# Sum fold, tile quantisation and one exponential moved between the rounds of an attention kernel

**Profiler page.** How to read it: one execution, slowest core, us unless ns; L and a number is a source line. 1 busy time by engine, 2 the same in 40 slices (tenths; PEclk the granted TensorE clock), 3 DMA queues, 4 the chain that set the end, 5 groups by cost and what they waited for, 6 DMA issues and landing times.

```text
span 1439.4 us, 26849 instructions
## 1 busy us (share of the span) xinstructions
PE 1324.5 (92%) x9694; PEld 742.6 (52%) x9694; DVE 1088.1 (76%) x2216; ACT 1007.3 (70%) x1319; POOL 1206.8 (84%) x567
## 2 busy tenths in 40 slices
PE   8999899988999999997999989998899999999898
PEld 5555445545554444554555544554454455555378
DVE  7778778876887878776778777887688777787624
ACT  5677777765777777775677777776676877777582
POOL 3789888986888888987898888998688899989946
PEclk9999999999999999999999999999999999999999
DMA  2111111211111211121221121121112111111474
GB/s 79 32 40 54 54 61 54 63 54 39 54 62 40 62 55 56 59 62 32 62 60 51 44 60 55 41 61 62 31 54 62 32 41 47 47 46 26 163 259 134
DMA packets 110656, 88.19 MB, mean 61 GB/s; under 512 B 70462, under 2 KB 84542, under 8 KB 110524
## 3 DMA queue, kind: packets, MB, share of 16 engines
q1 hardware_dynamic: 110524, 86.48, 19.8%
HBM read 70.19 MB, written 16.25 MB: 60 GB/s over the span
## 4 chain that ended last, share of the span: by engine, by line
POOL 29%; PE 22%; DVE 19%; issue 16%; ACT 11%; POOLq 0%; ACTq 0%; DVEq 0%
POOL prob_sum L1081 28%; DVE probs L1274 8%; DVE att L1225 7%; PE scores L615 7%; PE acc L710 4%; ACT probs L923 4%; ACT att L909 2%; PE extra L496 2%; PE peaks L598 2%; PE peaks L576 2%; ACT extra L850 2%; PE scores L790 2%; PE scores L622 1%; DVE extra L1170 1%; DVE quant_tmp L1171 1%
## 5 line engine op out<-in xcount | busy, mean ns | idle before, releaser
L1081 POOL TENSOR_TENSOR prob_sum<-prob_sum,probs 128x1024 f32<-128x1024 f32 x384 | 918.5, 2392 | 122.1 <-ACT probs L923 87.4
L1274 DVE TENSOR_TENSOR probs<-scores,max_rep 128x1024 f32<-128x1024 f32 x348 | 423.6, 1218 | 101.6 <-PE scores L615 76.1
L710 PE MATMUL acc<-probs,vals 128*64 128x512 f32 x2048 | 494.7, 604 | 0.0
L923 ACT ACTIVATE probs<-probs 128x1024 f32<-128x1024 f32 x348 | 368.6, 1061 | 143.0 <-DVE probs L1274 142.8
L1225 DVE CUSTOM_DVE_ANT_0 att<-peaks,att 128x512 f32<-128x512 f32 x492 | 318.5, 684 | 38.2 <-PE peaks L576 38.2
L909 ACT ACTIVATE att<-peaks 128x1024 f32<-128x1024 f32 x246 | 251.2, 1021 | 83.5 <-PE peaks L598 83.2
L615 PE MATMUL scores<-q_hi,k_hi 64*128 64x512 f32 x1024 | 260.1, 401 | 4.8 <-DVE probs L1274 4.8
L923 ACT ACTIVATE probs<-scores 128x1024 f32<-128x1024 f32 x164 | 168.0, 1024 | 133.0 <-PE scores L622 126.4
L615 PE MATMUL scores<-q_lo,k_hi 64*128 64x512 f32 x1024 | 253.7, 394 | 0.0
L615 PE MATMUL scores<-q_hi,k_lo 64*128 64x512 f32 x1024 | 253.7, 393 | 0.0
L710 PEld LDWEIGHTS acc<-probs,vals 128*64 128x64 f32 x2048 | 128.6, 137 | 213.9 <-issue 198.8
(11 more groups left out here) (186 smaller groups left out, 1541.0 us busy)
## 6 DMA issues: line engine op xcount, KB each, us to landing
max_rep<-max_scratch SPq DMA_DIRECT2D x63, 512.0 KB, 3.9
inv_sum<-inv_scratch SPq DMA_DIRECT2D x128, 128.0 KB, 2.9
att_scratch<-att SPq DMA_DIRECT2D x48, 256.0 KB, 2.3
probs<-att_scratch SPq DMA_DIRECT2D x8, 512.0 KB, 4.4
max_scratch<-turned SPq DMA_DIRECT2D x252, 1.0 KB
split_back<-att_scratch SPq DMA_DIRECT2D x6, 512.0 KB, 5.0
sums<-sum_scratch SPq DMA_DIRECT2D x128, 8.0 KB, 2.1
max_rows<-max_scratch SPq DMA_DIRECT2D x126, 2.0 KB
```

Of the source, the lines that this page charges most:

```text
L710: last = mm(acc[own[h], :], vals[(s // 2) % 2][:, j, own[h]], probs[j][:, h, :], start=(k == 0), stop=(k == KT - 1), tile_position=col[h])
L923: sa.activation(probs[j][:, :, :], src[:, :, :], ACT.Exp, scale=DH ** -0.5).then_inc(probs_ready, 1)
L1081: gp.tensor_tensor(prob_sum[s % 2][:, :, :], before[:, :, :], probs[order(s)[j]][:, :, :], ALU.add).then_inc(probs_summed, 1)
L1274: v.tensor_tensor(probs[j][:, :, :], scores[j % 2][:, :, :], max_rep[s % 2][:, :, :], ALU.subtract).then_inc(subtracted, 1)
```

**Old kernel.**

| | us |
|---|---|
| median of 3 runs | 1447.98 (1446.24 to 1448.57) |
| the profiled execution's own time | 1441.19 |
| its span | 1439.4 |
| TensorE matmul busy | 1324.5 (92%) |
| GpSimd busy | 1206.8 (84%) |
| VectorE busy | 1088.1 (76%) |
| ScalarE busy | 1007.3 (70%) |

**Reference program.**

```python
# x: (4, 1024, 128), 16 heads of 64
xn = layernorm(x)
Q, K, V = heads(xn @ Wq), heads(xn @ Wk), heads(xn @ Wv)
A = softmax(Q @ K.T / 8) @ V            # per batch and head, full 1024 x 1024
s = xn + gelu(A) @ Wpost
# blocks of 32 along a row, each scaled to 7.5 and rounded to the FP6 (e2m3) grid
f = mx_quantise(xn) @ mx_quantise(ffn_weight).T + ffn_bias
out = x + s * silu(f)
```

**Modification.** It does five things. `fold_sums` of an even step moves from the end of the odd step's first round to the end of its second. For most pairs (`in_gates`: not the first, not the last two, not those in which the next batch is transposed, 26 of 32) the tile is quantised in the two last tiles of the SBUF tensor `gate`, which nothing else holds yet, instead of in the PSUM bank `extra`; the inverse scaling (`unscale`) goes from the odd second round to the first, behind the Relu, and the quantisation from rounds two to four to rounds one and three. The copy of the values in the odd first round goes behind the Relu. And the second exponential of an even step's first round is deferred behind the Relu and the copy of `acc` of the second round.

```diff
     def deferred(s, r):
-        return s % 2 == 0 and 0 < r < 3 and by_vector(s, 2 * r) and by_vector(s, 2 * r + 1)
+        return s % 2 == 0 and r < 3 and by_vector(s, 2 * r) and by_vector(s, 2 * r + 1)
+
+    def in_gates(n):
+        return 0 < n < NP - 2 and not (n % HP == HP - 2 and n // HP + 1 < B)
...
+        def quant_space(n):
+            if in_gates(n):
+                return gate[:, NT - 2, :], gate[:, NT - 1, :]
+            return extra[:, 2 * P:3 * P], extra[:, 3 * P:4 * P]
...
             def unscale(t):
                 act.wait_ge(block_inverses, t // NB + 1)
-                act.wait_ge(extra_read, number["quant", t])
+                act.wait_ge(extra_read, number["turn_x", t - 1] if in_gates(t) else number["quant", t])
                 for c in range(QBK):
-                    last = sa.activation(extra[:, 2 * P + c * QB:2 * P + (c + 1) * QB], xn[t // NB][:, t % NB, c * QB:(c + 1) * QB],
+                    last = sa.activation(quant_space(t)[0][:, c * QB:(c + 1) * QB], xn[t // NB][:, t % NB, c * QB:(c + 1) * QB],
                                          ACT.Copy, scale=blk_inv[:, t, c:c + 1])
...
                 for r in range(4):
-                    if r == 0 and ahead and half == 1:
-                        copy_v(("v", n + 1, 1 if n > 0 else 0))
                     if s == 0:
                         copy_peaks(r, *fills(r)[0])
                     if paired(s, r) is not None:
                         rectify(*paired(s, r))
+                    if r == 0 and ahead and half == 1:
+                        copy_v(("v", n + 1, 1 if n > 0 else 0))
+                    if r == 0 and half == 1 and in_gates(n):
+                        unscale(n)
...
-                    if half == 1 and r == 1:
+                    if half == 1 and r == 1 and not in_gates(n):
                         unscale(n)
...
-                quantise(9 + 8 * t, part, None, quant[t % 2][:, :], extra[:, 2 * P:3 * P], extra[:, 3 * P:4 * P],
+                quantise(9 + 8 * t, part, None, quant[t % 2][:, :], *quant_space(t),
                          t, extra_read)
...
-                    if half == 1 and r == 3:
+                    if half == 1 and r == 3 and not in_gates(n):
                         quantise_tile(n, 3)
...
                         reduce_pair(*at)
+                    if half == 1 and r in (0, 2) and in_gates(n):
+                        quantise_tile(n, r)
+                        quantise_tile(n, r + 1)
...
-                    if half == 1 and r == 2:
+                    if half == 1 and r == 2 and not in_gates(n):
                         quantise_tile(n, 1)
...
-                    if half == 1 and r in (1, 2):
+                    if half == 1 and r in (1, 2) and not in_gates(n):
                         quantise_tile(n, 2 * r - 2)
...
-                    if s > 0 and (half, r) in ((0, 3), (1, 0)):
+                    if s > 0 and (half, r) in ((0, 3), (1, 1)):
                         fold_sums(s - 1)
```

**Effect.** Change in run time: +17.9%.

The changed kernel takes 1705.73 us (median, 1702.9 to 1706.88) against 1447.11 us for the kernel before in the same session: a ratio of 1.1787, 95% interval 1.1762 to 1.1812. It is 258.6 us slower, where 36 us faster were forecast.

A forecast was written before the change was run, and what follows sets the result against it. The prediction took TensorE as nearly full; its idle 0.34, 0.67 and 0.71 us a pair made 1.7, of which it kept 1.4. Over 26 pairs that is 36 us off 1448: 1412 us, range 1398 to 1435.

The forecast's parts named there:

- The step that failed: Ahead of the fourth odd round's projection: quantisation ends about when TensorE asks for the bank, removing 0.71 us idle a pair.
- The 0.67 us by the later fold: TensorE's idle time before the third odd round: the fold moves behind the pair maxima, which end about 1.2 us earlier.
- The 0.34 us by the deferred exponential: TensorE's idle time before the lower peaks of the even second round: deferring the exponential lets the Relu pass, removing it.
- From pair to program: For 26 of the 32 pairs, 1.4 us each makes 36 us, taking 1448 us to 1412 us.
- The rival that was named: Odd step gives nothing, GpSimd's second even addition comes 0.6 us later in 29 pairs: 1465 us; chance of slower 0.08.

**Why the prediction was wrong.**

**The main cause.** The forecast was 36 us faster; the kernel became 258.6 us slower. The prediction gave the move of the quantisation's operands from the PSUM bank to SBUF no cost and no reason for that; it asked only where the nine steps stand. In the bank each takes 0.3 us. In SBUF they stand beside GpSimd, which is busy 84% of the time in the kernel before. There a VectorE step with two SBUF inputs, or a tensor_scalar from SBUF to SBUF, waits until the GpSimd instruction in flight ends: up to 2.5 us instead of 0.29. The nine steps took 13.4 us a tile instead of 2.6, and 26 tiles make 279 us of VectorE, in front of subtractions and pair maxima for which TensorE then waited 5.25 and 3.93 us of a pair. With the tile alone put in SBUF and nothing moved, the kernel took 1648.11 us against 1445.45 before: 203 us by the place of the operands, and the rest comes with the earlier rounds, where more steps start beside an addition. With the quantisation back in the bank and at its old places, and the other moves kept, it took 1442.45 us. With six of GpSimd's seven additions a step halved in the changed kernel, it took 1473.27 us, and a step that met a halved one took 1.38 us instead of 2.4. With one of the two work tiles in SBUF, the other left in the bank and nothing moved, it took 1566.97 us, and the steps that read from the bank stayed at 0.3 us.

The Trainium skill, page "SBUF — State Buffer", section "Who interferes with whom", says that VectorE and GpSimd share a pair of SBUF ports, given to one instruction for its whole length, that a VectorE instruction with two SBUF inputs contends with a GpSimd instruction that reads SBUF, and that one in a two-port mode contends with GpSimd. This case's traces agree: 2.50 us against an addition of 2.40, 1.38 us against 1.35, and no wait for two-input steps with one input in PSUM. The ports themselves show in no trace, only the waits. The section also says that a tensor_reduce never contends on this chip; the fold, a transposing reduce that reads 1024 columns of SBUF, took 1.21 us at 824.43 in the changed kernel, in the middle of an addition.

**The step that failed**: "The quantisation, now partly in the idle stretch, ends about when TensorE asks for the bank, so the 0.71 us go too". It priced the steps in SBUF as in the bank. The idle stretch was VectorE's wait for GpSimd's last addition. An engine that idles because GpSimd is busy has no free time for work that GpSimd blocks. The 0.71 us ahead of the fourth odd round's projection became 3.93, and the 0.67 us ahead of the third odd round became 5.25.

**The 0.67 us by the later fold.** The prediction said that TensorE's wait of 0.67 us ahead of the third odd round goes when the sum fold moves behind that round's pair maxima. With the quantisation back in the bank and at its old places, that wait is gone. But the fold's 1.2 us came to stand with quantisation steps ahead of the next subtraction, and the fourth round waited 1.23 us instead of at most 0.15. Counted from the projection that opens the pair, TensorE reached the third odd round 1.3 us sooner than before (32.54 us against 33.87) and the fourth only 0.5 us sooner (37.98 against 38.46). So the fold moved the wait and gained nothing in the end: this term was mis-sized even without the block. A pair was 39.88 us instead of 40.37, 0.49 us for fold and deferral together, where the two terms had 1.0.

**The 0.34 us by the deferred exponential.** TensorE's wait of 0.34 us in the even second round, which the deferral was to remove, did go in the same run, and the matmul behind it came 0.5 us sooner in the pair. GpSimd's first even addition came 1.75 us later in the pair (1.6 were forecast), behind 3.19 us of idle time, and did not take it back: in the odd step the fold and the subtraction behind it start without idle time of VectorE, where the fold of before waited 1.99 us for GpSimd. GpSimd is near the limit all the same: in one pair its addition ends at 744.97, just when that subtraction starts. No run took the fold or the deferral alone.

**From pair to program.** With the quantisation put back, 0.49 us times 26 would be 13 us; measured were 3 (ratio 0.9977). In that kernel the waits of 1.23 and 0.71 us follow within 2 us of each other, and behind them the granted clock fell to the lower level, 1.2 GHz, for 3.4 us in ten of twenty pairs of equal work, which then took 41.4 us or more. The forecast put a change of the clock, 0.99 before, at nothing; the mean was 0.974 there and 0.915 in the changed kernel.

**The rival that was named** gave 1465 us, because the deferral leaves GpSimd's second even addition later. It had the right side and the wrong mechanism: with the deferral kept and the quantisation put back, the kernel was no slower than before. In the changed kernel GpSimd is less busy (70%), as a consequence.

**What stays open.** How much of the 258.6 us is clock alone was not separated, as no run held the clock. TensorE was busy 78.7 us longer for the same matmuls at a mean clock of 0.915, and in one pair, which grew by 11.5 us, TensorE's busy time grew by 3.4 and its idle time by 8.2; with the SBUF tile alone VectorE's 137 us became 203 us of time, which fits. Why the clock fell in ten pairs and not in the ten others is not known. The quantisation in rounds one and three with its tiles in PSUM was not tried, so whether the 0.71 us would have gone without the block is open too.

**What to carry to other kernels.**

Before an operation on VectorE moves from PSUM to SBUF, count its SBUF inputs and look at what GpSimd does at that moment: next to long GpSimd instructions a 0.3 us step costs up to the length of one more (2.45 us here instead of 0.29), and a chain of short dependent steps pays it again and again. Look in the trace before for an instruction whose maximum lies far over its median, here 2.46 us over 0.65, and ask what ran beside it. And a gap is free only for work that its cause does not block.

**What was not expected of the hardware.**

A wait of VectorE for GpSimd shows in the trace as the instruction's own duration, not as idle time: the share of busy time rose from 76% to 80% while the engine did the same work, and all 164 long steps of the quantisation (of 234) end 0.08 to 0.16 us behind the end of a GpSimd instruction. The reverse shows too: at 720.18 us of the kernel before, GpSimd's addition took 2.60 us instead of 2.39 beside the `early_diff` subtraction that had started at 719.88. And with the quantisation back in the bank the granted clock of TensorE fell for 3.4 us behind two waits of 1.23 and 0.71 us close together, in ten pairs and not in ten others of the same shape.
